# Gate and up projections of two units in plain fp32 instead of split fp32r

### Which function is being tuned?

```python
x = layernorm(x + linear_attention(x, W_qkv, W_out))       # (4, 512, 128), 16 heads of 8
rw = route(x, gate_w, gate_bias)                           # 64 experts, top 8 out of 4 of 8 groups
expert = [(silu(x @ Wg[e].T) * (x @ Wu[e].T)) @ Wd[e].T for e in range(64)]   # inner width 88
routed = sum(rw[:, e] * expert[e] for e in range(64))
shared = (silu(x @ Sg.T) * (x @ Su.T)) @ Sd.T              # inner width 176
out = layernorm(x + routed + shared)
```

### Which lines change?

Units 0 and 1 take their gate and up products as one plain fp32 product each, from the raw weights and the fp32 tokens. ScalarE and GpSimd make no halves for them. The lower half of the tokens is taken from `x1ts` in SBUF and no longer from PSUM. The slot waits of the rounding are shifted by two units.

```diff
+WIDE = 2
@@ GpSimd
-            def upper_weights(u):
-                pool.wait_ge(s_raw[u], 16)
-                G.tensor_copy(wh[:, u % W_SLOTS, 0:width(u)], raw[:, u % RAW_SLOTS, 0:width(u)]).then_inc(s_wh0, 1)
...
-                if u == 0:
-                    pool.wait_ge(s_wh0, 1)
-                else:
-                    pool.wait_ge(s_wh, u)
+                pool.wait_ge(s_wh, u - WIDE + 1)
...
-            upper_weights(0)
-            causal_part(0, 2)
-            causal_part(0, 3)
-            split_weights(0)
-            causal_part(1, 2)
-            causal_part(1, 3)
-            split_weights(1)
-            for u in range(2, UNITS):
+            for t in range(TILES):
+                for g in (2, 3):
+                    causal_part(t, g)
+            for u in range(WIDE, UNITS):
                 split_weights(u)
@@ ScalarE
-                if u >= W_SLOTS:
+                if u >= W_SLOTS + WIDE:
                     act.wait_ge(s_u, u + 1 - W_SLOTS)
...
-            split(1)
@@ VectorE
-                V.tensor_tensor(x1tl[:, own], x1tb[t], x1th[:, own].bitcast(f32), ALU.subtract).then_inc(s_x1l, 1)
+                V.tensor_tensor(x1tl[:, own], x1ts[:, own], x1th[:, own].bitcast(f32), ALU.subtract).then_inc(s_x1l, 1)
@@ TensorE
-                if u == 0:
-                    pe.wait_ge(s_x1l, TILES)
...
-                pe.wait_ge(s_wl, u + 1)
+                pe.wait_ge(s_wl, u - WIDE + 1)
...
-                if u < U_BANKS:
-                    pe.wait_ge(s_x1l, TILES)
-                else:
+                if u >= U_BANKS:
...
+            def whole_gate_up(u):
+                pe.wait_ge(s_raw[u], 16)
+                for dst, first, signal in ((gbk[u], 0, s_g), (ubk[u], CPU, s_u)):
+                    for c in range(CPU):
+                        last = mm(dst[:, OWN * c:OWN * c + OWN],
+                                  raw[:, u, P * (first + c):P * (first + c) + P], x1ts[:, :], start=True, stop=True)
+                    last.then_inc(signal, 1)
...
+            pe.wait_ge(s_x1ts, TILES)
+            for u in range(WIDE):
+                whole_gate_up(u)
             pe.wait_ge(s_x1h, TILES)
-            for u in range(7):
+            pe.wait_ge(s_x1l, TILES)
+            for u in range(WIDE, 7):
                 gate_up(u)
```

More of the change, by code:

```diff
@@ L245, in build @@
         s_rtt, s_rt = sem("s_rtt"), sem("s_rt")
-        s_wh0, s_wh, s_wl = sem("s_wh0"), sem("s_wh"), sem("s_wl")
+        s_wh, s_wl = sem("s_wh"), sem("s_wl")
         s_g, s_u, s_silu, s_p, s_h = sem("s_g"), sem("s_u"), sem("s_silu"), sem("s_p"), sem("s_h")
@@ L321, in lower @@
                                 hhi[:, u % H_SLOTS, :].bitcast(f32), ALU.subtract).then_inc(s_hlo_pool, 1)
-            pool.wait_ge(s_qx, HQ - 1)
-            upper_weights(0)
-            causal_part(0, 2)
-            causal_part(0, 3)
-            split_weights(0)
-            causal_part(1, 2)
-            causal_part(1, 3)
-            split_weights(1)
-            for u in range(2, UNITS):
+            for t in range(TILES):
+                for g in (2, 3):
+                    causal_part(t, g)
+            for u in range(WIDE, UNITS):
                 split_weights(u)
```

### What does the profiler show before the change?

One profiled execution on the slowest core, in us unless ns is written; L12 is line 12 of the kernel. 1 busy time (PEld: TensorE's weight loads), 2 busy tenths in 40 slices (PEclk: granted clock), 3 DMA queues, 4 the chain that ended last, 5 costly groups with the idle time before them and its releaser, 6 DMA issues.

```text
span 79.4 us, 1902 instructions; the slowest of 8 cores (78.1 to 79.4 us)
## 1 busy us (share of the span) xinstructions
PE 70.6 (89%) x561; PEld 63.5 (80%) x561; DVE 50.6 (64%) x132; ACT 47.6 (60%) x94; POOL 41.9 (53%) x36
## 2 busy tenths in 40 slices
PE   2994899794799999999999999999999999999900
PEld 1382495582599999999999999999999999999800
DVE  0008477337628789489956436489888888597170
ACT  0749285976893868865230665577888855585220
POOL 5000239569946589888500089857699560515000
PEclk9999999999956999999999999999999999999999
DMA  0684989998999300015667797540000000000002
GB/s 0 175 213 96 326 220 260 290 274 282 325 353 336 121 0 0 0 15 183 198 158 254 195 268 201 166 158 0 0 4 0 12 0 0 0 0 0 8 0 66
DMA packets 4474, 10.24 MB, mean 129 GB/s; under 512 B 496, under 2 KB 1520, under 8 KB 4464
## 3 DMA queue, kind: packets, MB, share of 16 engines
q1 hardware_dynamic: 4320, 10.05, 42.9%
q10 hardware_dynamic: 144, 0.07, 0.3%
HBM read 9.98 MB, written 0.13 MB: 127 GB/s over the span
## 4 chain that ended last, share of the span: by engine, by line
PE 81%; DVE 9%; issue 5%; ACT 1%; DVEq 0%; ACTq 0%
PE psum L802 17%; PE psum L801 17%; PE psum L805 17%; PE psum L844 12%; PE psum L690 3%; PE psum L717 3%; PE psum L852 2%; DVE bns L488 2%; PE psum L753 1%; PE psum L697 1%; DVE qx L538 1%; DVE rstd L496 1%; DVE yo L500 1%; PE psum L749 1%; DVE x1ts L506 1%
## 5 line engine op out<-in xcount | busy, mean ns | idle before, releaser
L315 POOL TENSOR_TENSOR wl<-raw,wh 128x512 fp32r<-128x512 f32 (+1 forms) x23 | 35.0, 1532 | 16.2 <-ACT wh L345 15.9
L801 PE MATMUL psum<-x1th,wh 128*128 128x256 f32 x92 | 28.3, 307 | 0.0
L802 PE MATMUL psum<-x1th,wl 128*128 128x256 f32 x92 | 26.7, 290 | 0.0
L805 PE MATMUL psum<-x1tl,wh 128*128 128x256 f32 x92 | 26.6, 289 | 0.0
L801 PEld LDWEIGHTS psum<-x1th,wh 128*128 128x128 f32 x92 | 18.1, 197 | 0.2
L802 PEld LDWEIGHTS psum<-x1th,wl 128*128 128x128 f32 x92 | 18.1, 196 | 0.2
L805 PEld LDWEIGHTS psum<-x1tl,wh 128*128 128x128 f32 x92 | 18.2, 198 | 0.0
L345 ACT ACTIVATE wh<-raw 128x512 fp32r<-128x512 f32 (+1 forms) x22 | 15.7, 722 | 0.0
L427 ACT ACTIVATE qx<-psum 128x512 f32<-128x512 f32 x12 | 7.2, 597 | 9.3 <-PE psum L805 9.2
L427 ACT ACTIVATE gates<-psum 128x512 f32<-128x512 f32 x11 | 6.6, 599 | 7.4 <-PE psum L805 7.0
L844 PE MATMUL psum<-att,raw 128*128 128x256 f32 x44 | 11.0, 379 | 0.0
(11 more groups left out here) (128 smaller groups left out, 99.8 us busy)
## 6 DMA issues: line engine op xcount, KB each, us to landing
raw<-w_units SPq DMA_DIRECT2D x23, 384.0 KB, 6.5
in_pre<-pre_in SPq DMA_DIRECT2D x1, 208.5 KB, 3.7
in_a<-a_in SPq DMA_DIRECT2D x1, 192.0 KB, 2.5
in_b<-b_in SPq DMA_DIRECT2D x1, 130.5 KB, 2.7
in_xpre<-x_pre_in SPq DMA_DIRECT2D x1, 128.0 KB, 3.6
in_const<-const_in SPq DMA_DIRECT2D x1, 128.0 KB, 3.5
in_router<-router_in SPq DMA_DIRECT2D x1, 128.0 KB, 4.8
out<-yo SPq DMA_DIRECT2D x1, 64.0 KB, 1.5
```

What stands on the lines that cost most here:

```text
L315: G.tensor_tensor(wl[:, u % W_SLOTS, 0:width(u)], raw[:, u % RAW_SLOTS, 0:width(u)], wh[:, u % W_SLOTS, 0:width(u)].bitcast(f32), ALU.subt ...
L801: mm(dst, big, hi, start=start, stop=False, skip_group_check=True)
L802: mm(dst, small, hi, start=False, stop=False, skip_group_check=True)
L805: return mm(dst, big, lo, start=False, stop=stop, skip_group_check=True)
```

### What were the times without the change?

| what | value |
|---|---|
| time, median of 2 runs | 80.82 us (80.78 to 80.87) |
| time of the profiled execution | 81.01 us |
| its span, slowest core (core 0) | 79.4 us, granted clock 0.979 |
| spans of the other seven cores | 78.1 to 78.5 us, granted clock 0.994 to 1.000 |
| busy PE, DVE, ACT, POOL | 70.6, 50.6, 47.6, 41.9 us |

### Did it help?

The kernel now needs 1.7% more time.

| what | before | after |
|---|---|---|
| time, median (runs) | 81.10 us (10) | 82.22 us (11) |
| lowest and highest | 80.06, 81.74 us | 82.09, 82.45 us |
| ratio, with its 95% interval | | 1.0174 (1.014 to 1.0209) |
| profiled execution and its span | 81.01, 79.4 us | 82.25, 80.7 us |
| cores with a low-clock stretch at the units, profiled execution | 1 | 5 |

The kernel became slower by 1.7%. The ratio compares fast runs only (seven of the ten before, with a mean of 80.83 us); the medians lie 1.12 us, or 1.4%, apart. On the chip of the first four experiments, the kernel before itself took 81.96 us, and the traces of the experiments show cores granted 0.81 for 5 to 15 us, all of it after 28 us. So those four runs are read by their stages ahead of 28 us and not by their whole time.

A forecast was written before the change was run, and what follows sets the result against it. TensorE was taken to bound the kernel where the change acts. Eight fp32 products (3.44 us) replacing two fp32r units (2.84 us) add 0.60 us, with nothing given back, for 81.4 us, range 80.5 to 82.0.

The forecast's parts named there:

- longer products: TensorE, units 0 and 1: eight fp32 products take 3.44 us against 2.84 for two fp32r units, +0.60 us.
- Nothing moves the start: TensorE ahead of the units: earlier operands let nothing start sooner, the router products already meet the token wait; no time given.
- The low clock: Slowest core, units 0 and 1: the low stretch keeps its place and length, so its 1.6 us loss stays.
- The forecast's route to the slower side: Units 0 and 1: low clock holds through all eight fp32 products, 6.88 us instead of 4.44; time 83.3 us.
- The level it started from: Whole kernel: the time before the change, 80.82 us, to which the forecast added 0.60 us.

The follow-up runs named there:

- the first four experiments: Changed kernel with subtraction from PSUM (83.79 us), with GpSimd held back (84.02), with TensorE's wait filled (82.86); kernel before with subtraction from SBUF alone (84.34).

### Why was the prediction wrong?

Predicted were 81.4 us, between 80.5 and 82.0. Measured were 82.22 us, with a ratio of 1.0174 (1.014 to 1.0209). Without the late start named below, the estimate is 82.22 - 0.43 = 81.79 us, inside the range.

The main cause of the outcome is two terms of about the same size on TensorE's path: longer products, which were forecast, and a later start, which was not. On a core at full clock units 0 and 1 take 3.33 us instead of 2.92 (+0.41), and the wait between the two router products ahead of them grows from 0.61 to 1.04 us (+0.43). Full-clock spans went from 78.2 to 79.0 us. On the slowest cores, which have a low-clock stretch, the units went from 4.44 to 5.02 us (+0.58), and with the 0.43 that makes 1.01 of the 1.12 us between the medians.

- **The longer products: right in kind, too large at full clock.** Forecast were 0.60 us more, from two fp32 down products in 0.86 us against 1.42 us for a unit of twelve fp32r products. At full clock the eight fp32 products took 3.33 us and not 3.44, the two split units 2.92 and not 2.84, so the difference was 0.41 us. On the slowest cores it was 0.58 us, but only because the low clock cost the units 1.69 us (5.02 - 3.33) instead of 1.52 (4.44 - 2.92). That this lies so near the 0.60 is in part luck.
- **Nothing moves the start: this step failed.** The forecast took the second token copy (20.86 us), the router product (21.29) and the first gate product (21.52) over unchanged, and gave no time to the edit on VectorE, the lower half of the tokens read from SBUF instead of PSUM. That subtraction then has two inputs in SBUF while GpSimd runs its own subtraction from SBUF. It took 0.71 and 1.20 us instead of 0.29, each time until 0.15 us after GpSimd's instruction ended, and the second token copy stood behind it. With the source alone put back, the subtraction took 0.29 us and the units started 0.86 us after the first router product (0.84 before, 1.28 changed). With GpSimd kept idle meanwhile, it took 0.29 us from SBUF as well. The page "SBUF — State Buffer" of the Trainium skill (section "SBUF: two separate sides") states that of a VectorE operation with two SBUF inputs and a GpSimd operation that reads SBUF, the one that starts first blocks the other for its whole instruction. The trace agrees for VectorE as the one that waits: both subtractions began while a GpSimd instruction ran and ended 0.15 us after its end.
- **The low clock: partly right.** The forecast had the stretch keep its place on the slowest core, and so it did. In the first profile it is on five cores instead of one. The forecast's route to the slower side, all eight products at half clock in 6.88 us, did not come: they took 5.02 us. The plain fp32 is neither needed for the stretch nor enough; TensorE's idle time ahead of the units has a part in it. The kernel before with the changed subtraction alone, every unit in fp32r, had a stretch at 0.50 on all eight cores, and the changed kernel with three idle-tile products put into the wait had none. For the median the spread over more cores matters little, since the kernel before has such a core in most runs too (11 of 12 in one series, and six of seven for the changed kernel beside it).
- **The level it started from.** The sum, 80.82 + 0.60 = 81.42 us, stood on two runs. Ten runs gave a median of 81.10, and twelve in a later series 81.09. Of the 0.80 us between the sum and the measured time, 0.28 is this base and 0.43 the late start, and the units give 0.02 back. The last 0.11 us has no shown cause (0.39 if the base is taken as the 80.83 us that the ratio rests on); on the two traced slowest cores the first router product itself came 0.09 us later (20.77 against 20.68), but on the other cores of the kernel before it came at 20.77 to 21.04 as well.

What was left of the change without its two side effects was measured as well: with the subtraction from PSUM and TensorE's idle time filled, plain fp32 units and all, the kernel took 80.44 us, 0.9924 of the kernel before (0.9894 to 0.9954) and 1.8 us under the changed kernel on the same chip. It is quicker than the kernel before although its units are longer: its cores span 78.6 to 79.0 us in the profiled execution, and none has the low-clock stretch that sets the slowest core before (79.4 us). How much of that each of the two fillings brings was not tried.

### What carries over to other kernels?

Read every operand that a diff moves, also those beside its subject: a VectorE operation that gets a second SBUF input can be held until a GpSimd instruction ends (0.71 and 1.20 us here instead of 0.29), and what stands behind it on VectorE waits too. Look in the timeline for what GpSimd runs at that moment, and keep one input in PSUM (0.29 us here) or the operation off the path. Where TensorE waits for a few tenths of a microsecond just ahead of dense work, look at the granted clock of each core, and price the half-clock stretch beside the wait.

### What did the runs show of the hardware?

A VectorE subtraction of 128x128 fp32 took 0.29 us with one input in PSUM while GpSimd ran, 0.29 us with both in SBUF while GpSimd was idle, and 0.70 to 1.20 us with both in SBUF while GpSimd subtracted from SBUF; GpSimd's instruction kept its 1.26 to 1.27 us on the changed kernel's slowest core.

A stretch at the low clock (0.50, which is 1.2 GHz) tended to come to more cores where TensorE waited longer ahead of the second router product, but not in every execution. In the profiled executions eight of eight cores had it where most waited about 0.9 us, five and none in two executions at 0.68, one or two at 0.26, and none where the wait was filled with products on an idle tile. Over all runs on one chip it was 25 of 56 cores for the changed kernel, 22 of 96 for the kernel before, and none of 56 with idle-tile products in the waits and the subtraction from PSUM. Which core it is changes from run to run. A stretch costs a core 1.7 us of span in the changed kernel (80.7 against 79.0 us) and 1.2 us in the kernel before (79.4 against 78.2).

One chip granted cores 0.81 for 5 to 15 us in the middle of the span, which the profiles of the other two series do not show. In its profiled executions all eight cores had it where two units were in plain fp32, and two cores where every unit was in fp32r. What sets it off was not tried.
